# First weights of an expert layer: loaded in four portions, one per round of an iterated inverse, instead of in one go

## The chip, the cores and the metric

One core of one Trainium2 chip runs the whole program in one launch. The metric is device time in microseconds (us) of an execution; smaller is better. The engines are TensorE (PE: matmuls; its weight loads are listed apart as PEld), VectorE (DVE), ScalarE (ACT), GpSimd (POOL) and SyncE (SP), which here only issues transfers (DMAs).

## The reference, cut to what matters

The program is a vision tower: a tokenizer, then four layers that each add an attention and a feed-forward branch to a residual of 1024 rows (4 images of 256) by 192. Two parts matter here. The attention of the second layer is a Nystrom attention: for each of 4 x 12 heads a 64 x 64 kernel is inverted by six rounds of

```python
KV = K @ V
V = 0.25 * V @ (13.0 * I - KV @ (15.0 * I - KV @ (7.0 * I - KV)))
```

The feed-forward branch behind it has 8 experts, of which each row takes its best two:

```python
hidden = gelu(einsum('ecd,edh->ech', padded, w1) + b1[:, None, :])   # w1: 8 x 192 x 768
out = einsum('ech,ehd->ecd', hidden, w2) + b2[:, None, :]
```

Everything is float32.

## The kernel before

The program is written by hand as a row of stages (`stage`, L104). In each stage every engine has its own list of instructions, they meet through semaphores, and all five meet again at the stage's end (L110). Nothing plans the order: it stands in the code.

`nystrom_attention` (L1193) runs four stages: projection, kernels, inverse, application. The 48 heads' matrices lie in pairs on the 128 partitions, so there are 24 pairs (`COMBOS`), cut into 3 groups of 8 (`G`, `PER`).

The inverse is `nystrom_invert` (L1548), 448.5 to 528 us of the span. First come the products "A" (line 1601), then six rounds (`ITERS`). In each round DVE writes 7I − KV into `inv_rest` for each group (L1627) and raises the semaphore `rest_ready` by one, three times in a round and 18 times in all; PE multiplies ("C" and "E", L1601), DVE subtracts each product from 15I and 13I (L1627 as well), PE makes the "next" products (L1597), which give the new V and the new KV together, and ScalarE takes them out of PSUM (L1613). Between these DVE inverts row sums (L1635). Each matmul of float32 is two matmul records and two weight loads in the trace: a round's C and E are 192 records, its "next" group 96.

SP has only one duty in this stage, handed in as the argument `load` (L1213): `load_experts` (L2047) for "moe1". `experts_w1` (`c.wres`) is a resident buffer of 16 experts by 1158 floats on each partition, of which this layer fills 8. It is allocated once two buffers of the earlier stages are gone, so the load can't start sooner. The five DMAs are: 96 partitions with the first half of the 192 input features (L2052), 32 partitions with the first part of the rest (L2053), two of 64 partitions each with the remainder, a half of the columns in each (L2055), and the biases (L2058):

```python
sp.dma_start(W[0:HF, 0:E, 0:FF], by_expert(w1[:, :, 0, :])).then_inc(c.wres_in, 16)
sp.dma_start(W[HF:P, 0:E, 0:FF], by_expert(w1[:, 0:P - HF, 1, :])).then_inc(c.wres_in, 16)
```

Each raises `wres_in` by 16; `wres_at` counts what has been asked for. The first reader is `experts_in_blocks` (L2061): DVE waits for `wres_in` and copies one expert's weights at a time into a working buffer (L2211), in a stage that begins near 572 us.

Of the kernel before, what the change touches and what calls it, by code (L numbers as in the profile page):

```python
# [24 lines left out]
P = 128  # L25
# [5 lines left out]
HF = D // 2  # L31
# [6 lines left out]
FF = 768  # L38
# [6 lines left out]
WROW = FF + FF // 2 + FT  # L45
# [57 lines left out]
@contextmanager  # L103
def stage(nc, names):  # L104

    scope = ExitStack()
    made = {n: scope.enter_context(nc.semaphore(n + f"_{nc.get_next_instruction_name()}")) for n in names.split()}
    for sem in Used.sems:
        nc.gpsimd.sem_clear(sem)
    with nc.Block() as block:  # L110
        yield block, made
    if Used.scope is not None:
        Used.scope.close()
    Used.scope, Used.sems = scope, [made[n] for n in names.split()]
# [1078 lines left out]
def nystrom_attention(c):  # L1193
    nc = c.nc
    with ExitStack() as mem:
        def sb(name, shape):
            return mem.enter_context(nc.sbuf_tensor(name, shape, F32))
        c.Vslots = sb("nys_Vslots", [P, NT, NH, SLOT])
        c.k1T = sb("nys_k1T", [P, PAIRS, T])
        c.k1inv = sb("nys_k1inv", [HF, 2, T])  # L1200
        c.W = sb("nys_W", [P, COMBOS, HD])
        c.KT = sb("nys_KT", [P, COMBOS, LM])
        c.AV = sb("nys_power_and_invT", [P, COMBOS, 2, LM])
        c.VT = c.AV[:, :, 1, :]
        c.dinv = sb("nys_dinv", [P, COMBOS])
        with ExitStack() as early:
            c.QL, c.KL = c.sb("nys_QL", [P, HG, B * LM], early), c.sb("nys_KL", [P, HG, B * LM], early)
            c.QT, c.KTok = c.sb("nys_QT", [P, HG, T], early), c.sb("nys_KT_feat", [P, HG, T], early)
            nystrom_project(c)
            nystrom_kernels(c)  # L1210
        c.wres = c.ctx.enter_context(c.nc.sbuf_tensor("experts_w1", [P, SE, WROW], F32, side="right"))
        c.wres_in, c.wres_at = c.ctx.enter_context(c.nc.semaphore("experts_w1_in")), 0
        nystrom_invert(c, lambda sp: load_experts(c, sp, "moe1", 8, b1=True))  # L1213
        nystrom_apply(c)


# [328 lines left out]
                                        ALU.mult).then_inc(s["vector_took"], 1)  # L1545


def nystrom_invert(c, load):  # L1548

    nc = c.nc  # L1550
    G, ITERS, BANKS = 3, 6, 8
# [3 lines left out]
    with ExitStack() as mem:  # L1555
# [12 lines left out]
            else:  # L1568
                order += [(("V", g, it), "s") for g in range(G)]
        with stage(nc, JOB_SEMS + "eyes_ready rest_ready") as (block, s):  # L1570
            block.sync(load)
            jobs = Jobs(c, s, order, list(range(BANKS)))

            def combos_of(key):

                name, g, _ = key
                return range(HALF * g, HALF * g + HALF) if name == "next" else range(PER * g, PER * g + PER)

            @block.tensor
            def _(pe):  # L1580
                for key, _ in order:
                    name, g, it = key
                    bank = jobs.bank(key)
                    jobs.bank_free(pe, key)
                    if name == "C":
                        pe.wait_ge(s["rest_ready"], it * G + g + 1)
                    if name == "E":
                        pe.wait_ge(*jobs.taken(("C", g, it)))
                    if name == "next":
                        pe.wait_ge(*jobs.taken(("E", g // 2, it)))  # L1590
                    if name == "V":
                        pe.wait_ge(*jobs.taken(("E", g, it)))
                    for i, co in enumerate(combos_of(key)):
                        for half, r in enumerate(half_rows):
                            at = (LM * half, LM * half)
                            if name == "next":
                                last = pe.matmul(bank[r, i * P:(i + 1) * P], R[r, co, :], AV[r, co, :, :].rearrange("p w l -> p (w l)"),  # L1597
                                                 start=True, stop=True, tile_position=at)
                            else:
                                lhsT, rhs = {"A": (c.KT, c.KT), "C": (A, R), "E": (A, R), "V": (R, c.VT)}[name]  # L1600
                                last = pe.matmul(bank[r, i * LM:(i + 1) * LM], lhsT[r, co, :], rhs[r, co, :],  # L1601
                                                 start=True, stop=True, tile_position=at)
                    last.then_inc(s["product_ready"], 1)
# [443 lines left out]
def load_experts(c, sp, name, E, b1=False):  # L2047

    w1, W = c.w[name + "_w1"], c.wres
    c.wres_at += 16 * (5 if b1 else 4)  # L2050
    by_expert = lambda m: m.rearrange("e p f -> p e f")
    sp.dma_start(W[0:HF, 0:E, 0:FF], by_expert(w1[:, :, 0, :])).then_inc(c.wres_in, 16)  # L2052
    sp.dma_start(W[HF:P, 0:E, 0:FF], by_expert(w1[:, 0:P - HF, 1, :])).then_inc(c.wres_in, 16)  # L2053
    for half in range(2):
        sp.dma_start(W[64 * half:64 * half + 64, 0:E, FF:FF + FF // 2],  # L2055
                     by_expert(w1[:, P - HF:HF, 1, half * FF // 2:(half + 1) * FF // 2])).then_inc(c.wres_in, 16)
    if b1:
        sp.dma_start(W[:, 0:E, FF + FF // 2:WROW], by_expert(c.w[name + "_b1"])).then_inc(c.wres_in, 16)  # L2058
# [861 lines left out]
def first_layers(c):  # L2920
    entangled_ffn(c)
    nystrom_attention(c)
# [241 lines left out]
```

## Time and profile before

| what | us |
|---|---|
| runs, median of 3 (lowest, highest) | 1245.43 (1240.25, 1248.59) |
| the profiled execution | 1248.43 |
| its span, first to last instruction | 1246.7 |
| PE busy in the span | 1046.0 |
| DVE, ScalarE, GpSimd busy | 519.8, 379.6, 286.6 |
| the stage of the inverse | 448.5 to 528 |

Busy times of engines overlap and don't add up to the span. A bracket at a row's end gives the idle time of that engine just before, and who ended it; "issue" means that nothing the profile shows was waited for. A row of the timeline merges equal instructions: its us are from the first one's start to the last one's end, so neighbours overlap a little. The DMA share is the mean busy share of 16 DMA engines and can read slightly over 1. The granted clock (PEclk) is 1.00 at TensorE's full 2.4 GHz and 0.50 at 1.2 GHz.

### The profile page before, as it was taken

To read this page: it belongs to the slowest core of one execution; us is meant where nothing else is said; L and a number is where in the kernel's file an instruction comes from. 1 tells how busy PE (TensorE), PEld (TensorE's weight loads), DVE (VectorE), ACT (ScalarE), POOL (GpSimd) and SP (SyncE) were. 2 spreads that over 40 slices of the span, in tenths; PEclk is the share of its full clock that TensorE was granted. 3 is DMA by queue.
4 is the path that set the end of the run, shared out by engine and by line. 5 is a ranking of instruction groups with operands and counts; after the bars stand their busy time and mean duration, and the time that the engine had idled before them with its cause. 6 is when DMAs were issued, how large, how long until landed. Compare 5 with 4: busy or idle time off the path is not lost. (4 is left out here: it accounts for less than half of the span.)

```text
span 1246.7 us, 21999 instructions
## 1 busy us (share of the span) xinstructions
PE 1046.0 (84%) x8683; PEld 823.1 (66%) x8683; DVE 519.8 (42%) x1264; ACT 379.6 (30%) x881; POOL 286.6 (23%) x324
## 2 busy tenths in 40 slices
PE   7788888698998979975999489659995989659995
PEld 7566576455556869954999355459994555449994
DVE  0483673455045345654222463442225155551222
ACT  0444534323323322311344230302222234422222
POOL 1100596311112000023543000023431100124431
PEclk9888988889898698965999689859997879759998
DMA  9500000000000051023754294016651700026553
GB/s 367 168 1 1 1 1 1 3 1 1 1 1 2 2 125 33 4 76 102 229 180 144 74 207 83 26 56 176 175 164 41 152 1 2 1 62 194 176 167 112
DMA packets 42214, 103.18 MB, mean 83 GB/s; under 512 B 6528, under 2 KB 22976, under 8 KB 41984
## 3 DMA queue, kind: packets, MB, share of 16 engines
q1 hardware_dynamic: 31632, 79.97, 23.1%
q0 software_dynamic: 7248, 16.03, 4.7%
q10 hardware_dynamic: 3232, 5.77, 1.3%
q8 instruction: 70, 1.15, 0.4%
q14 instruction: 32, 0.26, 0.1%
HBM read 90.25 MB, written 11.50 MB: 82 GB/s over the span
## 5 line engine op out<-in xcount | busy, mean ns | idle before, releaser
L2151 PE MATMUL psum<-moe_w,moe_hidden 128*128 128x192 f32 x552 | 99.4, 331 | 0.0
L248 PE MATMUL psum<-ident,normed 128*96 128x128 f32 (+1 forms) x168 | 35.7, 345 | 71.7 <-DVE normed L239 58.2
L2151 PEld LDWEIGHTS psum<-moe_w,moe_hidden 128*128 128x128 f32 x552 | 88.6, 190 | 2.9
L248 PEld LDWEIGHTS psum<-ident,normed 128*96 128x96 f32 (+1 forms) x168 | 21.4, 157 | 84.1 <-DVE normed L239 43.2
L2095 POOL DMA_INDIRECT returned_rows<-moe_rows,moe_goes_to x46 | 47.1, 1024 | 123.2 <-DVE moe_rows L2226 62.1
L2136 PE MATMUL psum<-moe_rowsT,moe_w 128*128 128x128 f32 x552 | 73.2, 285 | 1.9 <-ACT moe_rowsT L2176 1.2
L2136 PEld LDWEIGHTS psum<-moe_rowsT,moe_w 128*128 128x128 f32 x552 | 71.1, 201 | 2.8 <-ACT moe_rowsT L2176 1.6
L2195 ACT ACTIVATE moe_hidden<-psum,moe_w 128x128 f32<-128x128 f32 x138 | 38.1, 375 | 66.2 <-PE psum L2141 66.2
L1752 POOL DMA_INDIRECT moe_rows<-token_rows,moe_source x46 | 45.7, 993 | 27.9 <-issue 20.4
L2151 PE MATMUL psum<-switch_w,switch_hidden 128*128 128x192 f32 x276 | 49.7, 331 | 0.0
L2141 PE MATMUL psum<-moe_rowsT,moe_w 64*128 64x128 f32 x552 | 45.3, 299 | 0.0
L2151 PEld LDWEIGHTS psum<-switch_w,switch_hidden 128*128 128x128 f32 x276 | 44.3, 190 | 1.5
L192 ACT ACT_TABLE_LOAD x14 | 18.0, 1283 | 89.2 <-PEq L110 89.1
L2190 ACT ACTIVATE switch_hidden<-psum 128x384 f32<-128x384 f32 x46 | 20.1, 488 | 80.9 <-PE psum L2141 80.9
L2211 DVE COPY moe_w<-experts_w 128x1158 f32 (+1 forms) x46 | 35.0, 763 | 23.2 <-issue 17.1
L230 ACT ACTIVATE rstd<-mv,eps 128x2 f32<-128x2 f32 x56 | 16.2, 294 | 91.0 <-DVE mv L224 91.0
L2190 ACT ACTIVATE moe_hidden<-psum 128x384 f32<-128x384 f32 x46 | 20.1, 488 | 75.5 <-PE psum L2141 75.5
L2222 DVE TENSOR_TENSOR moe_rows<-psum,moe_b 128x192 f32<-128x192 f32 x23 | 8.2, 358 | 80.4 <-PE psum L2151 80.4
L2226 DVE TENSOR_SCALAR switch_rows<-psum 128x192 f32<-128x192 f32 x23 | 8.2, 358 | 79.6 <-PE psum L2151 79.6
L1601 PE MATMUL psum<-inv_rest,nys_power_and_invT 64*64 64x64 f32 x1152 | 37.6, 222 | 4.0 <-issue 3.0
L2226 DVE TENSOR_SCALAR moe_rows<-psum 128x192 f32<-128x192 f32 x23 | 8.2, 357 | 77.9 <-PE psum L2151 77.9
L2141 PEld LDWEIGHTS psum<-moe_rowsT,moe_w 64*128 64x128 f32 x552 | 36.2, 196 | 5.9 <-issue 0.7
(488 smaller groups left out, 2341.6 us busy)
## 6 DMA issues: line engine op xcount, KB each, us to landing
moe_w<-moe_w_dram SPq DMA_DIRECT2D x46, 576.0 KB, 3.9
switch_w<-switch_w_dram SPq DMA_DIRECT2D x23, 576.0 KB, 3.9
experts_w<-moe_w_dram SPq DMA_DIRECT2D x2, 2304.0 KB, 13.9
experts_w<-moe_w_dram SPq DMA_DIRECT2D x6, 768.0 KB, 20.4
experts_w<-switch_w_dram SPq DMA_DIRECT2D x1, 4608.0 KB, 24.9
experts_w<-switch_w_dram SPq DMA_DIRECT2D x3, 1536.0 KB, 37.8
patches<-patches_dram ACTq DMA_DIRECT2D x8, 512.0 KB, 12.0
patches<-patches_dram SPq DMA_DIRECT2D x8, 512.0 KB, 18.0
```

The costliest lines, as they stand in the source:

```text
L192: c.nc.scalar.activation(c.spare[:, :], c.spare_in[:, :], func)
L248: last = pe.transpose(jobs.bank(key)[0:n, i * P:(i + 1) * P], self.XN[:, 2 * q + i, lo:lo + n], self.c.ident[:, :])
L1601: last = pe.matmul(bank[r, i * LM:(i + 1) * LM], lhsT[r, co, :], rhs[r, co, :], start=True, stop=True, tile_position=at)
L1752: self.c.nc.gpsimd.indirect_dma_start(self.xs[:, b, :], None, self.c.token_rows, at).then_inc(self.c.soft[f"rows_in{b // 2}"], 16)
L2095: nc.gpsimd.indirect_dma_start(c.returns, at, xs[:, b, :], None).then_inc(soft["returned"], 16)
L2136: pe.matmul(banks[half][:, i * P:(i + 1) * P], r1[u][:, m * P:(m + 1) * P], xT[:, b % RINGX, 0, :], start=(i == 0), stop=False, skip_group ...
L2141: last = pe.matmul(banks[half][:, i * P:(i + 1) * P], r1[u][r, FF + i * P:FF + (i + 1) * P], xT[r, b % RINGX, 1, :], start=False, stop=(i ...
L2151: last = pe.matmul(c.bank[2 * u][:, 0:D], hid[b % 2][:, m, :], r2[b % RING2][:, m, :], start=(m == 0), stop=(m == FT - 1))
L2190: last = nc.scalar.activation(hid[b % 2][:, 3 * half:3 * half + 3, :].rearrange("p m n -> p (m n)"), src[:, 0:HALF], func)
L2195: last = nc.scalar.activation(hid[b % 2][:, m, :], src[:, i * P:(i + 1) * P], func, bias=r1[u][:, FF + HALF + m:FF + HALF + m + 1])
L2211: nc.vector.tensor_copy(r1[b % RING][:, 0:width], c.wres[:, 0:E, 0:width][:, e, :]).then_inc(s["w1_copied"], 1)
L2226: nc.vector.tensor_scalar(xs[:, b, :], c.bank[2 * (b % RING)][:, 0:D], 1.0, None, ALU.mult).then_inc(s["outputs_taken"], 1)
```

## The change

`nystrom_invert` no longer takes `load`. It has its own list for SP, which issues the same bytes in four portions of two experts each. Portion n waits for `rest_ready` to reach 3n + 1, issues the two large DMAs, waits for 3n + 3, and issues the other three. `wres_at` rises by 16 x 5 x 4 for 20 DMAs. `load_experts` stays as it is for the two later expert layers.

```diff
-        nystrom_invert(c, lambda sp: load_experts(c, sp, "moe1", 8, b1=True))
+        nystrom_invert(c)
...
-def nystrom_invert(c, load):
+def nystrom_invert(c):
...
-            block.sync(load)
+            @block.sync
+            def _(sp):
+                w1, W, b1 = c.w["moe1_w1"], c.wres, c.w["moe1_b1"]
+                c.wres_at += 16 * 5 * 4
+                by_expert = lambda m: m.rearrange("e p f -> p e f")
+                for n in range(4):
+                    e = slice(2 * n, 2 * n + 2)
+                    sp.wait_ge(s["rest_ready"], G * n + 1)
+                    sp.dma_start(W[0:HF, e, 0:FF], by_expert(w1[e, :, 0, :])).then_inc(c.wres_in, 16)
+                    sp.dma_start(W[HF:P, e, 0:FF], by_expert(w1[e, 0:P - HF, 1, :])).then_inc(c.wres_in, 16)
+                    sp.wait_ge(s["rest_ready"], G * n + 3)
+                    for half in range(2):
+                        sp.dma_start(W[64 * half:64 * half + 64, e, FF:FF + FF // 2],
+                                     by_expert(w1[e, P - HF:HF, 1, half * FF // 2:(half + 1) * FF // 2])).then_inc(c.wres_in, 16)
+                    sp.dma_start(W[:, e, FF + FF // 2:WROW], by_expert(b1[e])).then_inc(c.wres_in, 16)
```

The order of the other engines' instructions is the same. On SP, between the branch into the stage of the inverse (L1571) and the branch out of it, stood before:

```order
L1571 UNCONDITIONAL_BRANCH [waits barrier_Pool_Activation_PE_DVE_SP_release]
L2052 DMA experts_w<-moe_w_dram 96x8x768
L2053 DMA experts_w<-moe_w_dram 32x8x768
L2055 DMA experts_w<-moe_w_dram 64x8x384 x2
L2058 DMA experts_w<-moe_b_dram 128x8x6
L110 UNCONDITIONAL_BRANCH
```

Now the same place begins so, of which the last five rows' pattern comes three times more; the semaphore that is named in the waits is the one in whose place `rest_ready` stands:

```order
L1571 UNCONDITIONAL_BRANCH [waits barrier_Pool_Activation_PE_DVE_SP_release]
L1579 DMA experts_w<-moe_w_dram 96x2x768 [waits pool_step_I-478]
L1580 DMA experts_w<-moe_w_dram 32x2x768
L1583 DMA experts_w<-moe_w_dram 64x2x384 [waits pool_step_I-478]
L1583 DMA experts_w<-moe_w_dram 64x2x384
L1585 DMA experts_w<-moe_b_dram 128x2x6
```

Each DMA carries two experts instead of eight, and two of each five wait for DVE.

## Rows read from the trace of the kernel before

**Rows 1.** Busy time by part of the span (columns in the first row)

```profile
core 0: us, PE busy (x) PEld busy (x) DVE busy (x) ACT busy (x) POOL busy (x), PEclk, DMA share, GB/s
448.50:528.00 79.50, 70.38 (x1825) 69.08 (x1825) 51.15 (x79) 19.75 (x34) 0.00 (x0) 0.96 0.31 63
528.00:1246.70 718.70, 587.13 (x4153) 480.29 (x4153) 262.04 (x655) 202.63 (x477) 170.71 (x176) 0.85 0.41 113
```

**Rows 2.** PE in order of time, 448 to 530 us: start, us, engine, line, operation

```profile
455.44 1.26 PE L1601 MATMUL psum<-inv_rest,nys_power_and_invT 64*64 64x64 f32 x35 [0.26 <-DVE inv_rest L1627]
459.65 2.02 PE L1601 MATMUL psum<-inv_rest,nys_power_and_invT 64*64 64x64 f32 x61 [2.95 <-issue]
461.45 3.71 PE L1597 MATMUL psum<-nys_power_and_invT,inv_rest 64*64 64x128 f32 x64
469.24 3.68 PE L1597 MATMUL psum<-nys_power_and_invT,inv_rest 64*64 64x128 f32 x32 [4.07 <-issue]
472.70 6.87 PE L1601 MATMUL psum<-inv_rest,nys_power_and_invT 64*64 64x64 f32 x192
479.41 5.41 PE L1597 MATMUL psum<-nys_power_and_invT,inv_rest 64*64 64x128 f32 x96
...
490.56 5.44 PE L1597 MATMUL psum<-nys_power_and_invT,inv_rest 64*64 64x128 f32 x96
495.80 6.12 PE L1601 MATMUL psum<-inv_rest,nys_power_and_invT 64*64 64x64 f32 x192
501.73 5.44 PE L1597 MATMUL psum<-nys_power_and_invT,inv_rest 64*64 64x128 f32 x96
```

**Rows 3.** SP's queue in order of time, 440 to 560 us; then landings (us)

```profile
448.53 0.34 SPq L2052 DMA_DIRECT2D experts_w<-moe_w_dram  x1
...
550.80 0.39 SPq L1762 DMA_DIRECT2D token_rows<-normed  x1
...
experts_w<-moe_w_dram SPq DMA_DIRECT2D x1, 2304.0 KB, 14.4
experts_w<-moe_w_dram SPq DMA_DIRECT2D x3, 768.0 KB, 20.9
experts_w<-moe_b_dram SPq DMA_DIRECT2D x1, 24.0 KB, 21.4
```

**Rows 4.** Windows inside the stage, columns as in rows 1

```profile
459.65:465.15 5.50, 5.50 (x125) 5.27 (x125) 2.93 (x4) 1.79 (x3) 0.00 (x0) 1.00 1.03 206
465.15:469.25 4.10, 0.03 (x3) 0.02 (x2) 0.69 (x1) 0.60 (x1) 0.00 (x0) 0.89 1.09 207
469.25:475.10 5.85, 5.85 (x78) 5.85 (x80) 1.51 (x3) 1.20 (x2) 0.00 (x0) 0.50 0.63 98
...
490.50:501.70 11.20, 11.09 (x296) 10.98 (x293) 8.25 (x13) 3.58 (x6) 0.00 (x0) 1.00 0.02 5
```

**Rows 5.** DMA queues in 448.5:456.6, 456.6:458.2, 458.2:466.2, 466.2:467.8 and 474.2:530, in this order

```profile
DMA  0000049585989999996999999899999999999999
...
q1 hardware_dynamic: 507, 1.56, 87.3%
...
q8 instruction: 1, 0.02, 5.1%
...
q1 hardware_dynamic: 712, 1.66, 104.5%
...
q8 instruction: 1, 0.02, 5.4%
...
q8 instruction: 12, 0.20, 1.5%
```

**Rows 6.** DVE in order of time: first rest of two rounds, first weight copy

```profile
450.63 0.69 DVE L1627 SCALAR_TENSOR_TENSOR inv_rest<-nys_power_and_invT,inv_eyes 128x512 f32<-128x512 f32 x1
...
482.00 0.69 DVE L1627 SCALAR_TENSOR_TENSOR inv_rest<-nys_power_and_invT,inv_eyes 128x512 f32<-128x512 f32 x1 [0.83 <-ACT nys_power_and_invT L1613]
...
577.89 2.26 DVE L2211 COPY moe_w<-experts_w 128x1158 f32 x3 [3.13 <-remote]
```

## The prediction

> **What bounds the kernel now.** I read the span by parts first [rows 1]. TensorE (PE) is busy in 70.38 of the 79.5 us of the stage that the change touches, so what PE loses there is lost to the end unless another engine gives it back, and nothing else is long: VectorE (DVE) is busy for 51.15 us, ScalarE for 19.75. The same row bounds the idle time that a change here can remove: 79.5 − 70.38 = 9.1 us of 1246.7, and what a lower clock adds.
>
> Then PE in order of time [rows 2]. The reader should see a regular pattern from 479 us on: 96 records of the "next" products (5.4 us), 192 of the C and E products (6.1 us with the overlap), and again. The "next" groups begin at 490.56 and 501.73, so one round takes 11.17 us. The first two rounds don't look like this. They hold two idle stretches, 2.95 us before 459.65 and 4.07 us before 469.24, both ended by "issue": by nothing that any engine signalled, and both stretches cut a group in the middle (35 records, then 61; 64, then 32).
>
> What differs from the later rounds is the load. The stage's SyncE (SP) queue issues five DMAs from 448.53 on, 2304 + 3 x 768 + 24 = 4632 KB in all [rows 3], and until about 473 us the DMA engines are full: share 1.03 to 1.09 at 206 to 207 GB/s, and 0.63 of the 5.85 us from 469.25 [rows 4]. In a later round the share is 0.02, and PE has no idle stretch of that kind. The DMA rows name the link [rows 5]: a queue "instruction" (q8) moves one piece of 16 KB now and then. None moves from 448.5 to 456.6, one in the next 1.6 us, none from 458.2 to 466.2, one in the next 1.6 us; in the quiet 55.8 us after 474.2 there are 12, one in 4.7 us. PE runs 61 and 64 matmul records and as many weight loads between its two stops, about 250 instructions; 16 KB over 250 is about 64 bytes each. So a piece is a block of PE's own code, and PE stopped because its next block was late behind the load.
>
> The Trainium skill speaks to this (Runtime: NRT & Kernel Launch, section "Instruction fetch mechanics"): code comes in blocks of 16 KiB or 256 instructions by a DMA queue of the sequencer, and crossing into the next is mostly hidden. The block's size agrees with the row above; "mostly hidden" agrees with the 12 quiet fetches and not with the two under load. By that rule alone both stops would be something else and the change would be worth nothing (rival B).
>
> **The change part by part.** Sums are made against the profiled execution, 1248.43 us, of which the span is 1246.7; the median of the runs is 1245.43, 3.0 us less, and I apply the difference to the median.
>
> What goes, at most: the second "next" group starts at 479.41. Without the stops it would start one round after the first, and the first would start 2.95 us earlier than its 461.45, at 458.5: 458.5 + 11.17 = 469.7. That is 9.7 us. By parts: 2.95 + 4.07 of stops; 32 "next" records took 3.68 us after the second stop where 32 of 96 take 5.44/3 = 1.81 [rows 2], 1.87 lost; the 192 records after that lasted from 472.70 to 479.41, 6.71, where 495.80 to 501.73 is 5.93, 0.78 lost. Sum 9.67. The last two are the clock: it is granted at 0.50 from 469.25 to 475.10 (the 1.2 GHz level), directly behind the 4.07 us stop, while the 2.95 us stop was followed by 1.00 [rows 4]. No other part of the stage is late: DVE's subtraction takes 0.69 us under the load and after it [rows 6], so after the stops go, PE itself is next, as in the later rounds.
>
> What is added: the same bytes in 20 DMAs instead of five (15 more issues on SP; the first one before took 0.34 us [rows 3]), and eight waits on SP for DVE's rest_ready. Behind a waiting SP instruction stand only the later pieces and the branch at the stage's end; SP's next own DMA before was issued at 550.80. The fourth portion waits for the twelfth rest_ready, the fourth of six rounds. So nobody waits for SP: cost 0. The weights are first copied at 577.89 [rows 6]; the last portion would land near 491. Cost 0, and it would take 85 us of delay to cost anything.
>
> What is given back: each portion is 1158 KB, 1.19 MB, and at 207 GB/s [rows 4] fills the DMA engines for 5.7 us. I walk through the rounds. The first rest_ready is at 450.63 + 0.69 = 451.3, one in the later rounds 3.3 us after the "next" start (482.00 + 0.69 against 479.41) [rows 6]; data moves some 1.0 us after the issue (448.53, first packets near 449.5) [rows 3, 5]. So the portions fill 452.4 to 458.1, 462.9 to 468.6, 474.1 to 479.8 and 485.3 to 491.0. Blocks of 125 pairs counted on from the first stop end, without stops, near 456.7, 462.1, 467.0, 471.7, 477.3, 481.2, 487.7 and 491.6. I assume that a block is asked for when the one before it is entered, some 1 us ahead of its first record, since instructions queue ahead of the array; the trace doesn't show the request itself. A block lasts 3.9 us in the C and E products (125 of 192 records of 5.93) and up to 6.3 across a "next" group (5.44 and 29 records more), and no quiet fetch is late, so one takes 3.9 us or less. Under the long load it took 9.6 us from one restart of PE to the next (459.65 to 469.24), 6.6 of it until its data moved.
>
> Portion 0 begins after the request for the block due at 456.7 (made near 451): no stop. Portion 1: the request near 461 is again ahead of it, and the one near 465.8 has until 471.7, 3.1 us past the portion's end: no stop, narrowly. Portion 2: the request near 476.1 can be held until 479.8 and then needs up to 2.6 more, against 481.2: up to 1.2 us. Portion 3: the request near 486.5, held until 491.0, against 491.6: up to 2.2 us. Every request may also miss by a little where the walk says narrowly. Ends: 0, and 2.95 us for each portion, 11.8. A portion is a quarter of the old load and the walk, which is the nearest thing to a row, gives 0 to 3.4; I take 1.5. Stops of that size follow the 2.95 us one, which cost no clock.
>
> Sum: −9.7 + 1.5 = −8.2. 1248.43 − 8.2 = 1240.2 for the execution like the profiled one, 1245.4 − 8.2 = 1237.2 for the median.
>
> A measurement of this kernel tells about 1% (12.4 us) from no change; the runs before span 1240.25 to 1248.59. The most that the stage can give is 9.7 us. So the likeliest verdict is "within 1%", although I expect a true gain.
>
> **The rivals.**
> A: *the stop moves with the portion.* A fetch waits for what the DMA engines already hold, not for the length of the load; then every portion that meets a fetch holds up one block. For it: both fetches under load were late, and a round holds 2.3 blocks (96 + 192 records and as many weight loads, 576, over 250), so a portion of 5.7 us in 11.17 nearly always meets one. Against: after 469.24 no block was late, though the load went on until about 473. Three stops of 2.95 and no clock loss: 8.9 − 9.7 = −0.8, 1244.6.
> The Trainium skill has a rule that bears on this (DMA: Bandwidth & Descriptors, section "Queues, rings and completion order"): each DMA engine takes turns between queues, a packet of some 9 to 17 descriptors at a time, so a fetch waits for a packet and not for the backlog. Read so, it speaks against the change; the trace's 6.6 us until data moved under load neither confirms nor excludes it. Its time is rival A's.
> B: *the code isn't late because of the load,* and both stops stay where they are. Against it is that nothing like them stands in the four quiet rounds. 1245.4.
> C, the other side: *every portion starves a block long enough to drop the clock.* Place: the four rounds with portions. Price: 4.07 for the stop and 2.65 (1.87 + 0.78) for the clock, 6.7 each, 26.9 for four, less 9.7: +17.2, 1262.6. It decides from 2.4 us for each portion on (9.7 over 4), and passes 1% from 5.5 us. Against: it needs a fetch held for over 8 us by a load of 5.7.
> D: *more than the stage.* The stages behind start at another moment, and a stretch at half clock there shrinks. After 528 us the granted clock is 0.85 over 718.7 us [rows 1]; a 1% move in PE's 587 us is 5.9: −8.2 − 5.9 = −14.1, 1231.3. Nothing in the rows says which way such a shift goes.
>
> **How the numbers follow.** Forecast 0.62 (own range 1233 to 1242), A 0.20, B 0.06, C 0.04, D 0.08. The range leaves out C, most of D's far side and a small part of the rest: 1230 to 1247. Faster by over 1% (below 1233.0): D's larger part and the forecast's lowest tail, 0.12. Slower by over 1%: C, 0.04. Within 1%: 0.84.
>
> **What would show it.** Right: in the profile after, no "issue" stop of PE over 2 us in the stage; the DMA share high in four stretches of about 5.7 us, 11 us apart; granted clock 1.00 from 448.5 to the stage's end; "next" groups 11.2 us apart from the first on; the stage's PE end near 517 instead of 527. Rival A: one stop of 2 to 4 us for each portion. B: the two stops at the same groups with no portion at work. C: four stops with 0.50 behind each. D: stage as forecast and a time more than 12 us lower. The forecast is wrong if the stage shortens by under 5 us, or if the time moves by an amount that the stage doesn't show.

## The result, and the profile after

The changed kernel takes 1235.52 us (median of 7 runs, 1230.52 to 1239.13) against 1242.34 us (7 runs, 1240.25 to 1248.59) before: ratio 0.9937, 95% interval 0.9916 to 0.9957. A second comparison gave 0.9924 (0.9895 to 0.9953). So the gain is real, 0.0063 x 1242.34 = 7.8 us and 0.0076 x 1244.57 = 9.5 us by the two, and under the 1% that was named as the bound, though the second interval reaches 1.05%. The forecast was 8.2 us.

The span of the profiled execution by parts, cut where the stage of the inverse begins and ends, which answers to [rows 1]:

```profile
448.50:521.30 72.80, 67.72 (x1825) 66.54 (x1825) 51.06 (x79) 19.77 (x35) 0.00 (x0) 1.00 0.31 69
521.30:1233.80 712.50, 580.25 (x4153) 475.23 (x4153) 261.76 (x655) 202.72 (x477) 170.68 (x176) 0.86 0.41 114
```

The stage is 72.8 us long where it was 79.5, and its clock is 1.00 where it was 0.96. PE in order of time, to compare with [rows 2]. The changed kernel's lines from the stage on are 15 higher, so L1616 is the old L1601 and L1612 the old L1597:

```profile
448.83 3.02 PE L1616 MATMUL psum<-nys_KT 64*64 64x64 f32 x96 [0.95 <-PEq L110]
451.65 0.31 PE L1616 MATMUL psum<-inv_rest,nys_power_and_invT 64*64 64x64 f32 x3
452.46 2.98 PE L1616 MATMUL psum<-inv_rest,nys_power_and_invT 64*64 64x64 f32 x93 [0.50 <-issue]
455.69 1.26 PE L1616 MATMUL psum<-inv_rest,nys_power_and_invT 64*64 64x64 f32 x35 [0.26 <-DVE inv_rest L1642]
458.66 2.02 PE L1616 MATMUL psum<-inv_rest,nys_power_and_invT 64*64 64x64 f32 x61 [1.71 <-issue]
460.46 5.46 PE L1612 MATMUL psum<-nys_power_and_invT,inv_rest 64*64 64x128 f32 x96
465.70 6.14 PE L1616 MATMUL psum<-inv_rest,nys_power_and_invT 64*64 64x64 f32 x192
471.64 5.48 PE L1612 MATMUL psum<-nys_power_and_invT,inv_rest 64*64 64x128 f32 x96
...
488.09 4.74 PE L1616 MATMUL psum<-inv_rest,nys_power_and_invT 64*64 64x64 f32 x145
493.61 1.55 PE L1616 MATMUL psum<-inv_rest,nys_power_and_invT 64*64 64x64 f32 x46 [0.78 <-issue]
...
517.36 3.00 PE L1616 MATMUL psum<-nys_power_and_invT,inv_rest 64*64 64x64 f32 x96
```

The two stops of 2.95 and 4.07 us are gone, and smaller ones stand in their place: 0.50 behind the third record of the first C product, 1.71 at the old place behind the 35 records, 0.78 in the fourth round. None has a half clock behind it. The "next" groups begin 11.2 us apart, but for the one behind the 0.78 us stop, which comes 12.2 us after the one before it. I measure the stage from the first "A" record to the first of the V products, because both stand in the code once: 517.36 − 448.83 = 68.53 us, where it was 524.06 − 448.58 = 75.48.

The load, in windows laid on the first, second and last portion and on the gap between the first two, against [rows 4]:

```profile
452.50:458.00 5.50, 4.19 (x128) 3.92 (x128) 5.46 (x9) 0.00 (x0) 0.00 (x0) 1.00 0.97 213
458.00:463.80 5.80, 5.14 (x123) 5.15 (x125) 3.16 (x5) 1.66 (x3) 0.00 (x0) 1.00 0.04 8
464.80:470.50 5.70, 5.59 (x174) 5.48 (x171) 4.61 (x7) 1.20 (x3) 0.00 (x0) 1.00 0.91 203
488.00:493.50 5.50, 4.72 (x151) 4.47 (x147) 4.55 (x7) 0.64 (x2) 0.00 (x0) 1.00 0.79 203
```

Shares of 0.79 to 0.97 for five to six microseconds, and 0.04 between. In SP's queue the portions go out at 451.61, 463.81, 475.01 and 486.18. The first weight copy that reads them:

```profile
571.27 2.26 DVE L2226 COPY moe_w<-experts_w 128x1158 f32 x3 [3.19 <-remote]
```

It starts 50.0 us after the end of the inverse's stage where it was 577.89 − 528.00 = 49.9, and some 77 us after the DMA engines go quiet near 494.

The profiled executions differ by 12.9 us, of which the stage explains some 7. The rest is PE behind the stage: the same 4153 matmul records take 580.25 us where they took 587.13, at a granted clock of 0.86 for 0.85. That isn't the change's: the kernel before, profiled again, took 1241.77 us with a stage as long as the first time, and its row for what lies behind the stage reads:

```profile
528.30:1240.10 711.80, 579.03 (x4153) 474.49 (x4153) 261.83 (x655) 202.72 (x477) 170.78 (x176) 0.86 0.42 114
```

So the execution that was profiled first was one with more half clock behind the stage, and the rivals' verdict has to be read from the stage and from the ratios, not from two spans.

### The profile page after: what moved, and what is told of

Its sections match the earlier page's. It is cut to its first block and busy times, and to the rows that moved or that the text cites. A ratio compares the mean times of both kernels' runs of the same rounds, so it can differ in the third digit from the quotient of the medians.

```text
span 1233.8 us, 22014 instructions
## 1 busy us (share of the span) xinstructions
PE 1036.6 (84%) x8683; PEld 815.8 (66%) x8683; DVE 519.3 (42%) x1264; ACT 379.7 (31%) x881; POOL 286.5 (23%) x324
## 3 DMA queue, kind: packets, MB, share of 16 engines
q8 instruction: 70, 1.15, 0.4%
## 5 line engine op out<-in xcount | busy, mean ns | idle before, releaser
L1616 PE MATMUL psum<-inv_rest,nys_power_and_invT 64*64 64x64 f32 x1152 | 36.9, 219 | 3.8 <-issue 3.0
```

## The experiments

All of them change the load only; the stage's products, their order and the result are those of the kernel before. Where a row has two entries, two executions were profiled, and each text below calls them the first and the second profile. Stops are PE's idle times ended by "issue" inside the stage, in order.

| kernel | stops, us | first A to first V, us | ratio to before (95%) |
|---|---|---|---|
| before, twice | 2.95 4.07 / 0.50 4.45 2.71 | 75.48 / 76.01 | |
| changed, twice | 0.50 1.71 0.78 / 0.89 | 68.53 / 66.65 | 0.9937 (0.9916 to 0.9957) / 0.9924 (0.9895 to 0.9953) |
| one go, a round later | 4.47 2.71 | 75.79 | 0.9994 (0.9976 to 1.0013) |
| load in the next stage | none | 65.52 | 0.9932 (0.9906 to 0.9957) |
| two portions | 2.64 2.82 | 74.53 | 0.9999 (0.998 to 1.0017) |
| 20 DMAs, no waits, twice | 3.35 0.81 / 0.21 3.53 | 71.46 / 72.14 | 0.9981 (0.9962 to 1.0) / 0.9973 (0.9952 to 0.9993) |
| four portions, one wait each | 0.23 1.71 1.18 0.91 | 70.07 | 0.9954 (0.9936 to 0.9972) |
| eight portions, twice | 0.50 / none | 65.56 / 65.52 | 0.9921 (0.9899 to 0.9943) / 0.9889 (0.9858 to 0.9919) |
| four portions, bytes doubled | 0.18 1.66 1.61 1.61 0.81 1.15 1.35 0.18 | 75.45 | one time, 1245.76 us |
| 40 DMAs, no waits | none | 65.83 | 0.9905 (0.9867 to 0.9943) |

**The load in one go, held until the second round.** Are the stops tied to the load or to a place in the code?

Below, `first(e)` issues the two large DMAs of the experts e and `second(e)` the other three.

```diff
-                for n in range(4):
+                sp.wait_ge(s["rest_ready"], G + 1)
+                first(slice(0, 8))
+                second(slice(0, 8))
```

> The load in one go as before (five DMAs), but held until the first rest of the second round. Theory: no stop over 1 us before about 462 us, then two or three stops of 2 to 4 us, 6 to 9 us in sum, while the load lasts, with half clock behind one; the first products of the V group start 73 to 77 us after the stage's start, as before (75.5). Rival (the stops belong to a place in the code, not to the load): the stop behind the 35 records in the first round stays at 2 to 3 us although no load is on.

PE in order of time:

```profile
453.33 3.02 PE L1621 MATMUL psum<-inv_rest,nys_power_and_invT 64*64 64x64 f32 x96 [0.26 <-DVE inv_rest L1647]
...
467.32 1.69 PE L1617 MATMUL psum<-nys_power_and_invT,inv_rest 64*64 64x128 f32 x27
473.48 5.41 PE L1617 MATMUL psum<-nys_power_and_invT,inv_rest 64*64 64x128 f32 x69 [4.47 <-issue]
478.67 1.85 PE L1621 MATMUL psum<-inv_rest,nys_power_and_invT 64*64 64x64 f32 x56
483.23 5.73 PE L1621 MATMUL psum<-inv_rest,nys_power_and_invT 64*64 64x64 f32 x136 [2.71 <-issue]
```

The 35 + 61 records of the first round are one group of 96 now: no stop there. Two stops come with the load, in the second and third rounds, 7.18 us in sum where it was 7.02. That settles rival B. The interval between the two restarts is 483.23 − 473.48 = 9.75 us, and it was 469.24 − 459.65 = 9.59 in [rows 2] and 470.72 − 460.93 = 9.79 in the second profile of the kernel before: under a full load of the large DMAs PE restarts 9.6 to 9.8 us apart, in all three.

**The load in one go, one stage later.** What is the stage worth without any load?

The first line goes from `nystrom_invert`, the others come into the stage of `nystrom_apply`.

```diff
-            block.sync(load)
...
+            @block.sync
+            def _(sp):
+                load_experts(c, sp, "moe1", 8, b1=True)
```

> The load in one go as before, but issued one stage later, in the application of the inverse. Theory: the stage of the inverse has no stop over 0.6 us, the V products start 65.5 to 66.5 us after the stage's start (75.5 before, 68.5 in the changed kernel). In the next stage the load ends near 540 us; PE's code there lasts longer for each block, so it loses 0 to 4 us; ratio 0.990 to 0.996. Rival: the load costs the same wherever it stands, since as many blocks meet it: ratio 0.998 to 1.002.

No stop, 65.52 us: the floor of the stage, 9.96 us under the first profile of before, where the prediction had 9.7. The total gains no more than the changed kernel does. The load costs something in its new place too: the first rows of expert outputs go back 583.38 − 447.59 = 135.8 us after the stage's start, but 583.14 − 449.00 = 134.1 in the first profile of the eight portions, whose stage is as short. The changed kernel has 586.38 − 448.83 = 137.6 and, profiled again, 582.61 − 448.46 = 134.2, so its own two profiles lie on both sides.

**Two portions of four experts.**

```diff
-                for n in range(4):
-                    e = slice(2 * n, 2 * n + 2)
-                    sp.wait_ge(s["rest_ready"], G * n + 1)
+                for n in range(2):
+                    e = slice(4 * n, 4 * n + 4)
+                    sp.wait_ge(s["rest_ready"], 2 * G * n + 1)
...
-                    sp.wait_ge(s["rest_ready"], G * n + 3)
+                    sp.wait_ge(s["rest_ready"], 2 * G * n + 3)
```

> Two portions of four experts, in rounds one and three. Theory: each fills the DMA engines for 11.4 us, so a block asked for at its start waits nearly as long as under the whole load: one stop of 2 to 4 us in each, 4 to 7 us in sum; ratio 0.995 to 0.999, between before and the changed kernel. Rival (each portion costs one block's stop whatever its length): two stops instead of the changed kernel's three or four, 1.5 to 2.5 us in sum, ratio 0.992 to 0.994.

One stop in each portion, 5.46 us in sum, each with a half clock behind it, as the theory had it; the ratio is worse than it said, 0.9999. Halving the load's length, and the DMAs with it, isn't worth much: 75.7 − 74.5 = 1.2 us of the stage, from one profile.

**The 20 DMAs without waits, twice.** The size of the DMAs alone:

```diff
-                    sp.wait_ge(s["rest_ready"], G * n + 1)
...
-                    sp.wait_ge(s["rest_ready"], G * n + 3)
```

> The 20 small DMAs of the change, issued back to back at the stage's start, without the eight waits. Theory (PE's code block waits as long as the DMA engines stay full): the load is one stretch of about 22 us again, so two stops of 3 to 4 us each, 6 to 8 us in sum, at the same records as before, and a stretch at clock 0.50 behind one of them; time as before, ratio 0.998 to 1.002. Rival (a fetch waits for the DMA that an engine is working on, and what helps is that each DMA is a quarter as large): stops of 3 us in sum as in the changed kernel or less, ratio near 0.994.

> The 20 DMAs without waits, looked at again, since the first look had fewer and shorter stops (4.16 us) than the theory said (6 to 8). If smaller DMAs alone let fetches through, the sum is again 3 to 5 us and the ratio 0.996 to 0.999. If the first look was chance, the sum is 6 to 8 us as in the kernel before.

Neither side of the first expectation is met; the second expectation, smaller DMAs, is. With the load one unbroken stretch the sum of stops is 4.16 and 3.74 us, not 6 to 8 and not 3 or less, and the stage is 71.46 and 72.14 us. The stretch at half clock came as the theory had it, and the ratios lie nearer to its side. The windows show the load as full as before (share and rate in the last two columns), and PE's rows where the stops were:

Windows of the first profile:

```profile
449.50:472.50 23.00, 18.29 (x459) 17.42 (x455) 14.64 (x24) 3.58 (x6) 0.00 (x0) 0.93 0.94 209
```

PE of the first profile:

```profile
455.58 3.22 PE L1621 MATMUL psum<-inv_rest,nys_power_and_invT 64*64 64x64 f32 x96 [0.26 <-DVE inv_rest L1647]
...
465.65 3.32 PE L1617 MATMUL psum<-nys_power_and_invT,inv_rest 64*64 64x128 f32 x32 [3.35 <-issue]
...
472.57 3.14 PE L1621 MATMUL psum<-inv_rest,nys_power_and_invT 64*64 64x64 f32 x98 [0.81 <-issue]
```

and of the second:

```profile
456.68 2.02 PE L1621 MATMUL psum<-inv_rest,nys_power_and_invT 64*64 64x64 f32 x61 [0.21 <-issue]
...
465.72 3.68 PE L1617 MATMUL psum<-nys_power_and_invT,inv_rest 64*64 64x128 f32 x32 [3.53 <-issue]
```

with the window between these two restarts:

```profile
456.68:465.72 9.04, 5.51 (x126) 5.27 (x126) 4.70 (x7) 2.39 (x4) 0.00 (x0) 0.94 1.07 227
```

The stop behind the 35 records, 2.95 and 4.45 us in the kernel before, is gone in one profile and 0.21 us in the other. The second stop stays, 3.35 and 3.53 us: the restarts of the second profile are 9.04 us apart at a share of 1.07, under DMAs of 576 KB, hardly less than the 9.6 to 9.8 under 2304 KB. So the smaller DMAs help at the first block of the load, and little at the next. Without any wait, cutting the DMAs to a quarter is worth 75.7 − 71.8 = 3.9 us of the stage (means of two profiles each); the waits bring the other 71.8 − 67.6 = 4.2.

**Four portions with the bytes doubled.** Each portion loads its two experts' weights (not the biases) a second time, into slots 8 to 15 that this layer doesn't use, so the DMA engines stay full for four rounds; there is no second wait. Of the four DMAs added to each portion the first is shown:

```diff
+                    e, dup = slice(2 * n, 2 * n + 2), slice(8 + 2 * n, 10 + 2 * n)
...
+                    sp.dma_start(W[0:HF, dup, 0:FF], by_expert(w1[e, :, 0, :])).then_inc(c.wres_in, 16)
```

> The changed kernel's four portions, each with its weights loaded a second time into the buffer's eight free slots, so that each fills the DMA engines for about 11 us, a whole round; without the second wait. Theory: every one of the first four rounds has a load behind every request, so the stops come back in each of them, 2 to 4 us each, 8 to 16 us in sum, with clock 0.50 behind the longer ones; V products 76 to 84 us after the stage's start, later than in the kernel before. Rival (what costs is the load's first 20 us, at the stage's entry): stops of 3 to 7 us in sum, all before 470 us.

PE in order of time, the rows with stops of the first two rounds:

```profile
458.39 2.02 PE L1632 MATMUL psum<-inv_rest,nys_power_and_invT 64*64 64x64 f32 x61 [1.66 <-issue]
...
465.51 1.96 PE L1628 MATMUL psum<-nys_power_and_invT,inv_rest 64*64 64x128 f32 x32 [1.61 <-issue]
...
471.88 3.14 PE L1632 MATMUL psum<-inv_rest,nys_power_and_invT 64*64 64x64 f32 x98 [1.61 <-issue]
...
477.33 3.98 PE L1628 MATMUL psum<-nys_power_and_invT,inv_rest 64*64 64x128 f32 x69 [0.81 <-issue]
...
488.11 0.50 PE L1632 MATMUL psum<-inv_rest,nys_power_and_invT 64*64 64x64 f32 x10 [1.15 <-issue]
...
499.76 1.55 PE L1632 MATMUL psum<-inv_rest,nys_power_and_invT 64*64 64x64 f32 x46 [1.35 <-issue]
```

and windows of the same run, columns as in [rows 1]:

```profile
452.00:458.00 6.00, 4.34 (x128) 3.93 (x128) 5.96 (x9) 0.00 (x0) 0.00 (x0) 1.00 0.97 217
458.00:463.80 5.80, 5.41 (x125) 5.27 (x125) 2.94 (x5) 1.79 (x3) 0.00 (x0) 1.00 0.87 189
464.50:470.50 6.00, 4.75 (x126) 4.62 (x126) 3.04 (x5) 1.23 (x3) 0.00 (x0) 1.00 1.05 228
...
463.00:464.50 1.50, 0.90 (x17) 0.66 (x13) 0.52 (x1) 1.16 (x2) 0.00 (x0) 1.00 0.05 12
...
475.00:477.50 2.50, 1.69 (x32) 1.48 (x29) 1.55 (x2) 0.60 (x1) 0.00 (x0) 1.00 0.06 16
```

Twice the bytes, and the stage is as long as before, 75.45 us. The stops do come back in each of the four rounds, as the theory had it, and the rival that puts them in the first 20 us falls. But they are 0.8 to 1.7 us, not 2 to 4, and no clock is lost. The restarts are 465.51 − 458.39 = 7.12, 471.88 − 465.51 = 6.37 and 477.33 − 471.88 = 5.45 us apart, less than under the large DMAs. But this isn't the size of the DMAs alone. The load has a gap after each portion (the last two windows); the first and the third of these intervals reach into one, and the second begins 2 us after a portion's first issue at 463.54. Where the same DMAs left no gap, in the run without waits, an interval was 9.04 us. What this run does show is the length of a portion at one size of DMA: with one wait each and the bytes once the stage takes 70.07 us (below), with the bytes twice 75.45.

**Forty DMAs without waits.**

```diff
-                for n in range(4):
-                    e = slice(2 * n, 2 * n + 2)
-                    sp.wait_ge(s["rest_ready"], G * n + 1)
+                for n in range(8):
+                    e = slice(n, n + 1)
...
-                    sp.wait_ge(s["rest_ready"], G * n + 3)
```

> One expert in each DMA, 40 DMAs back to back at the stage's start, no waits. Under a full load a block of code took 9.6 to 9.8 us from one restart of PE to the next with eight experts in a DMA, and 5.5 to 7.1 with two. If the size of the DMAs sets that time, it is under 5.5 us here, so stops of 0.3 to 2 us, under 3.5 us in sum, V products 66 to 70 us after the stage's start (71.5 and 72.1 with 20 DMAs), ratio 0.992 to 0.997. If size doesn't matter and the 20 DMAs did better by their order alone, stops of 3 to 5 us in sum and 71 to 73 us as with 20 DMAs.

PE in order of time:

```profile
453.69 3.02 PE L1621 MATMUL psum<-inv_rest,nys_power_and_invT 64*64 64x64 f32 x96 [0.26 <-DVE inv_rest L1647]
456.54 5.41 PE L1617 MATMUL psum<-nys_power_and_invT,inv_rest 64*64 64x128 f32 x96
461.78 6.10 PE L1621 MATMUL psum<-inv_rest,nys_power_and_invT 64*64 64x64 f32 x192
467.68 5.75 PE L1617 MATMUL psum<-nys_power_and_invT,inv_rest 64*64 64x128 f32 x96
```

and windows of five microseconds over the load:

```profile
453.00:458.00 5.00, 4.74 (x140) 4.61 (x136) 5.00 (x9) 0.37 (x1) 0.00 (x0) 1.00 0.75 198
458.00:463.00 5.00, 5.00 (x116) 5.00 (x112) 2.06 (x4) 3.21 (x6) 0.00 (x0) 1.00 0.53 146
463.00:468.00 5.00, 4.88 (x162) 4.77 (x160) 4.99 (x9) 0.00 (x0) 0.00 (x0) 1.00 0.75 176
468.00:473.00 5.00, 4.92 (x90) 4.71 (x88) 2.80 (x4) 2.79 (x5) 0.00 (x0) 1.00 0.70 200
```

No stop at all, and 65.83 us: the floor within 0.3 us, without a single wait, and better than either side expected. The expectation had taken its 5.5 to 7.1 us for two experts from the doubled run and left out the 9.04. And this is no proof of size alone. SP needs 0.33 to 0.6 us for most of the issues, 40 of them last from 446.79 to 473.70, and the DMA share is 0.53 to 0.75 in the load's windows, where the larger DMAs had 1.03. Smaller DMAs and idle time of the DMA engines come together here, and no run separates the two.

**Eight portions of one expert, twice.** Two in each of four rounds (x is 0 and 1), at the first rest and behind the last C product:

```diff
+                        if x == 0:
+                            sp.wait_ge(s["rest_ready"], G * n + 1)
+                        else:
+                            sp.wait_ge(s["vector_took"], G + 2 * G * n + G)
```

> One expert for each portion, two portions in each of four rounds (the first at the round's first rest, the second behind its last C product). Theory (a block waits for what is left of the load when it is asked for): each portion fills the DMA engines for 2.9 us only, which the 3.9 to 6.3 us of a block cover: no stop over 0.6 us, sum under 1.0, V products 65.5 to 66.5 us after the stage's start, 2 to 3 us better than the changed kernel; ratio 0.990 to 0.993. Rival (each portion costs its stop): eight portions cost more than four, sum of stops over 4 us, ratio 0.997 or more.

> Eight portions again, to compare with the changed kernel (0.9937 and 0.9924). The stage should end at its floor again: no stop over 0.6 us, V products 65.5 to 66.0 us after its start. Ratio 0.989 to 0.995: 1 to 3 us under the changed kernel, which is about as small as the intervals.

PE in order of time, first profile, and a window over its load:

```profile
452.63 2.98 PE L1627 MATMUL psum<-inv_rest,nys_power_and_invT 64*64 64x64 f32 x93 [0.50 <-issue]
455.86 3.06 PE L1627 MATMUL psum<-inv_rest,nys_power_and_invT 64*64 64x64 f32 x96 [0.26 <-DVE inv_rest L1653]
458.71 5.46 PE L1623 MATMUL psum<-nys_power_and_invT,inv_rest 64*64 64x128 f32 x96
```

```profile
452.70:493.50 40.80, 40.21 (x1077) 39.75 (x1079) 31.92 (x48) 10.91 (x19) 0.00 (x0) 1.00 0.42 115
```

The floor again, 65.56 and 65.52 us. Its one stop of 0.50 us costs nothing, since the C products of the first round wait for DVE anyway. The ratios, 0.9921 and 0.9889, are the best of the study together with the forty DMAs (0.9905), but the intervals overlap the changed kernel's. That its stage is 1.1 to 3 us shorter is shown; that the whole kernel is faster than the changed one isn't.

**The changed kernel with one wait for each portion, and the two repeats.**

```diff
-                    sp.wait_ge(s["rest_ready"], G * n + 3)
```

> The changed kernel without its second wait of each portion: all five DMAs of a portion go out at the round's first rest. The load of a portion is the same 5.7 us, with no gap inside it. Theory: the second wait brings little; stops of 2 to 4 us in sum, V products 67.5 to 69.5 us after the stage's start, ratio 0.992 to 0.996. Rival (the gap lets the fetch through): sum of stops over 5 us.

> The changed kernel unchanged, looked at again: do its stops of 0.50, 1.71 and 0.78 us come back at the same records? If a stop is set by where the portion falls against the block of code, all three return within 0.3 us, and the V products start 68.5 us after the stage's start. If they are chance of one execution, the sum moves by over 1 us. Ratio 0.992 to 0.996 either way.

> The kernel before unchanged, looked at again. Set by the load's place: stops of 2.95 and 4.07 us at the same records, 75.5 us from the stage's start to the V products, one stretch at clock 0.50. Chance: a sum of stops between 4 and 9 us.

With one wait the stops are 0.23, 1.71, 1.18 and 0.91 us, 4.03 in sum, and the stage 70.07 us, 0.6 over the range given; the ratio of 0.9954 is worse than the changed kernel's two. That points to some 2 us for the pause inside a portion, but from one profile, and the two profiles of the changed kernel differ by 1.9 us themselves.

The repeats show what is chance. In the changed kernel the last stop comes back (0.78, 0.89), the other two don't, and the stage is 1.9 us shorter. The kernel before has the 0.50 us stop behind the third record in its second profile and not in its first, with the same code. So the block at the stage's entry is sometimes late by itself, and where a load is on, the stop at the next block is then longer or there at all (4.45 for 2.95 us before, 1.71 for none changed; the eight portions had no second one). The sum of stops moves by 0.6 us before and by 2.1 us in the changed kernel. Mean of two profiles: 75.7 and 67.6 us, 8.2 us apart.

## Why the prediction was right, and where its steps missed

**The cause: right.** PE stopped for its own code behind the load. The load moved a round later took the stops with it; with no load there are none. Rival B (the stops have another cause) is out. The link can be seen directly, too, for the queue "instruction" can be read in windows of 0.1 us. These are its rows in 456.70:456.80 and 466.30:466.40 of the kernel before, in 462.70:462.80 of the second profile without waits and in 469.10:469.20 of the doubled run:

```profile
q8 instruction: 1, 0.02, 81.1%
...
q8 instruction: 1, 0.02, 86.2%
...
q8 instruction: 1, 0.02, 84.2%
...
q8 instruction: 1, 0.02, 79.2%
```

PE restarts at 459.65, 469.24, 465.72 and 471.88, 2.7 to 3.0 us later. The same holds for every stop of the table: a piece of 16 KB starts to move 2.6 to 3.1 us before the restart (2.3 to 2.6 for the short stops at the stage's entry).

**What goes, at most: right.** 9.7 us forecast, 9.96 measured against the stage without a load in the first profile, 10.49 in the second.

**What is added: right.** Nobody waited for SP, and the weights had landed some 77 us before their first reader.

**What is given back: right in size, by a walk that was partly wrong.** The term was 1.5 us, bounds 0 to 11.8. The two profiles of the changed kernel lose 3.0 and 1.1 us against the floor; that the stage's mean gain comes out at the 8.2 us of the forecast is luck, since the two profiles before and after allow 7 to 9.4. The walk gave nothing to portion 0, because it had the block asked for ahead of the load. In the first profile the block at the stage's entry came late, the piece of the next one moved only at 455.6, inside the portion, and PE stopped for 1.71 us; in the second neither happened. The walk gave up to 1.2 us to portion 2, which lost nothing, and up to 2.2 to portion 3, which lost 0.78 and 0.89.

**The mechanism behind that term: right, but not the only lever.** The prediction took the load's length as what a block waits for, each portion being "a quarter of the old load". At one size of DMA this holds: the same 20 DMAs take 71.8 us of stage without waits and 67.6 in portions. But a portion's DMAs are also a quarter as large, and the prediction gave that no term. 20 DMAs without waits already save 3.9 of the 8.2 us, nearly all of it at the first block. Why smaller DMAs help there stays open: SP also issues them over a longer time, until 461 us where the four weight DMAs of the kernel before are out by 452.7, so the DMA engines hold less at first. Rival A held that a fetch waits for what the DMA engines already have in hand, whatever the load's length. Its time, 1244.6, was wrong because it gave each of three portions the old stop of 2.95 us; the changed kernel's stops are 2.99 us in sum in one profile and 0.89 in the other.

The rule that the prediction quoted from the Trainium skill (DMA: Bandwidth & Descriptors, section "Queues, rings and completion order"), that an engine drains a whole packet of one queue before it turns to the next, is neither confirmed nor excluded: no run here shows what a piece of code waits for.
The other rule of the Trainium skill (Runtime: NRT & Kernel Launch, section "Instruction fetch mechanics"), that crossing into the next block is mostly hidden, agrees with this stage's rounds without a load, where PE has no stop, and not with those under one, where a block was up to 4.47 us late.

**Rival C (slower):** it needed 2.4 us for each portion. The changed kernel lost 0.3 to 0.75 us on average. Even with doubled bytes no stop reached 1.7 us and no clock was lost.

**Rival D (more than the stage):** the profiled spans, 12.9 us apart, look like it; the second profile of the kernel before, 6.9 us shorter behind the same stage, shows that it was chance.

**What would show it:** "no stop over 2 us" and "clock 1.00" came out in both profiles; the DMA share was high in four stretches, their issues 11.2 to 12.2 us apart. "PE's end near 517" was too early. It is the end with nothing given back, 527.1 − 9.7; the prediction's own sum of 8.2 gives 518.9, and the two profiles end at 517.36 + 3.00 = 520.4 and 515.11 + 3.00 = 518.1.

## What to carry to other kernels

When TensorE idles in the middle of a group with nothing to wait for while a large load runs, look for its instruction blocks in the DMA rows: here each was 2.7 to 4.5 us late, and some 2.7 us of half clock came on top. Cut the load into smaller DMAs before adding a wait: one expert for each DMA reached the stage's floor with no semaphore at all, though there SP's issues also left the DMA engines idle for a part of the time. The stops themselves are all that such a change can give, 10 us of 1240 here, and a stage without a load measures them.

## What the runs showed of the hardware

Under a full load of DMAs a piece of PE's own code can be late enough to stop PE, and PE then restarts 2.6 to 3.1 us after the piece starts to move. Two restarts lie 9.59, 9.79 and 9.75 us apart where the largest DMAs have 2304 KB (DMA share 1.05 in the first), 9.04 where they have 576 KB and leave no gap (1.07), and 7.12, 6.37 and 5.45 where they have 576 KB in portions with gaps between them. With DMAs of 288 KB and a share of 0.53 to 0.75 there was no stop. The clock took a different course after stops of similar length: 1.00 behind one of 2.95 us in the first profile of the kernel before, 0.50 behind one of 2.71 us in its second profile and in the run with the load held back. And the block at the stage's entry was 0.50 us late in one of two profiles of the kernel before, of the changed kernel and of the eight portions, with the same code both times; in the changed kernel its piece moves at 449.8, before the load's first issue at 451.61, so that stop isn't the load's.
